# One more spilled unit per head, four operations for a head's sums, and neg masks made in pairs

## Chip, cores and metric

One Trainium2 chip, all 8 cores, each core with its own 768 rows of the output and no exchange between cores. The metric is the device time of the slowest core in microseconds.

## Reference

A graph attention layer with 8 heads, added to its input, and a layer norm. N = 6144 nodes, 512 features in, 64 out per head:

```python
h = einsum('ni,hif->hnf', x, W)
s1 = einsum('hnf,hf->hn', h, a1)
s2 = einsum('hnf,hf->hn', h, a2)
scores = leaky_relu(s1[:, :, None] + s2[:, None, :], negative_slope=0.2)
scores = where(adj[None] > 0, scores, -9e15)
att = softmax(scores, axis=-1)
out = einsum('hnm,hmf->hnf', att, h)          # then heads side by side: (6144, 512)
return layernorm(x + elu(out))
```

x is (6144, 512) float32, adj is (6144, 6144) int32 and sparse (about 1% ones).

## The kernel before

exp(leaky_relu(s1 + s2)) is exp(s1 + s2) where the sum is positive and exp(0.2 (s1 + s2)) where it isn't, so a head's sums over the neighbours are two masked sums, each of values that depend on the neighbour alone (exp(s2) h or exp(0.2 s2) h), scaled afterwards by a factor of the row. The masks are bytes read as 8 bit floats: `pos` (neighbour and sum positive) and `neg` (neighbour and sum not positive). TensorE multiplies the masks, 128 neighbours by 128 rows, with the values in two halves of 16 bits (high and low, 2 x 65 = 130 columns: 64 features and the denominator).

**Projection stage.** 48 tiles m of 128 nodes. SP's queue loads x in 24 chunks and adj in 48 tiles (five slots; `load_adj(m)` waits until tile m - 5 is turned into bytes). ScalarE and VectorE split x into halves; TensorE makes h (L856) and the scores (L841, L843); VectorE weighs a tile with exp(0.2 s2) out of PSUM into the float32 buffer `big` (`weigh_neg`, L547, six buffers) and subtracts the high half (`low_neg`, L553). `to_bytes` (L519) turns adj into the bytes of `near`, at a pace that `bytes_made(m)` sets. Tiles 24 to 39 are also stored from `big` to the DRAM tensor `weighed_rows` (`spill`, L276), ten tiles behind the loads. ScalarE and VectorE make the first signs and four steps of masks in this stage.

**Attention stage.** 8 heads h of 12 steps g (s = 12 h + g), four tiles each; two steps make a unit of eight tiles, whose pos values `vp` are made once per head and unit. On VectorE the order of step s is written out by hand:

```python
pos_mask(s)                               # L584, waits for TensorE's step s-4 and both engines' signs
...                                       # left over to_bytes; at even s: join(u) L602, if not spilled
signs(s + 1)                              # L565, one tile of four; ScalarE makes the other three (L422)
weigh_pos(u)                              # L612, even s
gather(h - 1, 0); neg_mask(s); gather(h - 1, 1)
low_pos(u - 1)                            # L618, even s
join_sums(h - 1)                          # one step after gather
```

A unit's values in float32 come back from the halves in `vn` by `join`, or, where they were spilled (tiles 24 to 39, two of six units), from DRAM by SP's `load_unit` (L289). ScalarE makes the high half (`high_pos`, L433). `pos` and `neg` are rings of four steps, `sign` of two. TensorE's step s (L902) waits for `vp_ready`, `masks_ready` and, from head 2 on, for the accumulators of head h - 2 to be read.

A head's sums: when TensorE's last step of the head is done, ScalarE copies the two neg accumulators out of PSUM into `sums` (`copy_neg`, L442, 390 columns each), and VectorE adds the pos accumulators times `ratio` row by row in six operations of 130 columns (`gather`, L627); this stands at step 1 of the next head (at step 2 for head 0). `join_sums` (L636, L639) adds low and high halves into `total`, which GpSimd divides (`divide`: L350, L352, L354). The tail of the last head, elu, layer norm and a check of the denominators follow, with the division on VectorE.

Of the kernel before, what the change touches and what calls it, by code (L numbers as in the profile page):

```python
# [3 lines left out]
def build(nc, x_c, x_own, adj_own, adj_t, w, a1, a2, out):  # L4
# [13 lines left out]
    ALU = mybir.AluOpType  # L18
# [4 lines left out]
    P = 128  # L23
# [3 lines left out]
    H, F = a1.shape  # L27
# [3 lines left out]
    PAIR = 2 * F1  # L31
# [9 lines left out]
    SIGNS, RING = 2, 4  # L41
    U_AHEAD = 2
    BIGS = 6
    SPILL_FROM, SPILL_TO = 24, 40
    ASLOTS = 5
    S_LEAD = 2
    LEAD_EVERY = 4
# [24 lines left out]
    with keep:  # L72
# [4 lines left out]
        with ExitStack() as ph:  # L77
            def sem(name):
                return ph.enter_context(nc.semaphore(name))
# [78 lines left out]
            def acc_bank(h, half, side):  # L158

                return (ACC_BANKS * h + 2 * half + side) % 8  # L160
# [26 lines left out]
            joined, weighed, vp_high, vp_ready = sem("joined"), sem("weighed"), sem("vp_high"), sem("vp_ready")  # L187
            sign_act, sign_dve = sem("sign_act"), sem("sign_dve")
            pos_ready, masks_ready, masks_used = sem("pos_ready"), sem("masks_ready"), sem("masks_used")
            neg_copied, acc_read, total_ready = sem("neg_copied"), sem("acc_read"), sem("total_ready")  # L190
            den_ready, rden_ready = sem("den_ready"), sem("rden_ready")
            att_ready, min_ready, exp_ready = sem("att_ready"), sem("min_ready"), sem("exp_ready")
            own_loaded, pos_added, z_ready = sem("own_loaded"), sem("pos_added"), sem("z_ready")
# [10 lines left out]

            EARLY_AT, EARLY_EVERY = S1_AT + 12, 4
            SPILL_LAG = 10
            assert EARLY_AT + RING * EARLY_EVERY + 1 < MT

            def bytes_made(m):

                return 0 if m < XS else (min(m, 28) - XS + 1) * 5 // 4 + max(m - 28, 0) * 2 // 3

            def read_at(h):

                return 2 if h == 0 else 1

            def early(m):

# [30 lines left out]
            def _(sp):  # L249
# [7 lines left out]
                def load_adj(m):  # L257

                    if m >= ASLOTS:
                        sp.wait_ge(near_ready, m - ASLOTS + 1)  # L260
                    sp.dma_start(adj_in(m), adj_t[m * P:(m + 1) * P, :]).then_inc(adj_loaded[m % ASLOTS], 16)
# [50 lines left out]
                        load_row(0)  # L312
                late = TPC * CHUNKS - SPILL_LAG
                for m in range(bytes_made(TPC * (CHUNKS - 1)), MT):
                    if late < SPILL_TO:
                        spill(late)
                        late += 1
                    if m == MT - 1:
                        for u in range(SPILL_FROM // UT, SPILL_TO // UT):
                            load_unit(u)  # L320
                    load_adj(m)
                load_row(1)
                for u in range(SPILL_TO // UT, UNITS):
                    if u >= 2 * UPH - 1 and (u + 1) % UPH == 0 and u + 1 < UNITS:
# [14 lines left out]
            @block.gpsimd  # L339
            def _(pool):  # L340
                nc.gpsimd.memset(ident[:], 0.0).then_inc(ident_zero, 1)
                pool.wait_ge(ident_zero, 1)
                nc.gpsimd.affine_select(out=ident[:], in_=ident[:], compare_op=ALU.not_equal, fill=1.0, base=0,
                                        pattern=[[-1, P]], channel_multiplier=1).then_inc(ident_ready, 1)
                nc.gpsimd.memset(minus_half[:], -0.5).then_inc(consts, 1)
                nc.gpsimd.memset(minus_one[:], -1.0).then_inc(consts, 1)
                def divide(h):

                    pool.wait_ge(total_ready, h + 1)
                    nc.gpsimd.tensor_scalar_max(den[:], total[:, h % 2, :, F], TINY).then_inc(den_ready, 1)  # L350
                    pool.wait_ge(den_ready, h + 1)
                    nc.gpsimd.tensor_tensor(rden[:], den[:], minus_one[:], ALU.pow).then_inc(rden_ready, 1)  # L352
                    pool.wait_ge(rden_ready, h + 1)
                    nc.gpsimd.tensor_tensor(att[:, :, h, :], total[:, h % 2, :, 0:F],  # L354
                                            rden[:][:, :, None].broadcast_to([P, J, F]), ALU.mult).then_inc(att_ready, 1)


                pool.wait_ge(s2_max_ready, 1)
                nc.gpsimd.partition_all_reduce(c_max[:], s2_max[:], P, RMAX).then_inc(c_ready, 1)
                pool.wait_ge(consts, 2)  # L360
                for h in range(H - 1):
                    divide(h)
                for half, tiles in enumerate(ROW_HALVES):
                    at = slice(tiles[0], tiles[-1] + 1)
                    pool.wait_ge(eps_added, half + 1)
                    nc.gpsimd.tensor_tensor(rstd[:, at], spread[:, at], minus_half[:, at], ALU.pow).then_inc(pow_ready, 1)
                pool.wait_ge(fail_ready, 1)
                nc.gpsimd.partition_all_reduce(fail_all[:], fail[:], P, RMAX).then_inc(fail_max, 1)

            @block.scalar  # L370
            def _(act):
# [60 lines left out]
                        act.wait_ge(masks_used, UPS * (u - XS + 1))  # L432
                    nc.scalar.mul(vp[:, slot_of(u), :, 0:F1], unit_big(u), 1.0 / LOW).then_inc(vp_high, 1)  # L433

                def copy_neg(h):
                    act.wait_ge(masks_used, (h + 1) * GROUPS)
                    if h >= 1:
                        act.wait_ge(total_ready, h)
                    else:
                        act.wait_ge(near_ready, MT)  # L440
                    for half, rows in enumerate(ROW_HALVES):
                        nc.scalar.copy(sums[:, rows[0]:rows[-1] + 1, :].rearrange("p j c -> p (j c)"),  # L442
                                       psum[:, acc_bank(h, half, 1), 0:len(rows) * PAIR]).then_inc(neg_copied, 1)

                def take_exp(part):

                    act.wait_ge(att_ready, TAIL[part].stop)
# [41 lines left out]
                for s in range(RING, STEPS):  # L489
                    u = s // UPS + U_AHEAD  # L490
                    if s % UPS == UPS - 1 and u < UNITS:
                        high_pos(u)
                    if s + SIGNS < STEPS:
                        signs(s + SIGNS)
                    h, g = divmod(s, GROUPS)
                    if h >= 1 and g == read_at(h - 1) - 1:
                        copy_neg(h - 1)
                take_exp(0)
                copy_neg(H - 1)
                take_exp(1)  # L500
                for half, tiles in enumerate(ROW_HALVES):

# [6 lines left out]
            def _(dve):  # L509
# [78 lines left out]
                def neg_mask(s):  # L588
                    dve.wait_ge(pos_ready, s + 1)
                    nc.vector.tensor_scalar(words(neg, s % RING), words(pos, s % RING), NEG_SHIFT, POS * EACH_BYTE,  # L590
                                            ALU.logical_shift_right, ALU.bitwise_and).then_inc(masks_ready, 1)

                def join(u):

                    h, tiles = unit_tiles(u)
                    dve.wait_ge(vn_low, min(tiles.stop, MT))
                    if u >= BIGS:
                        dve.wait_ge(vp_ready, u - BIGS + 1)
                    else:
                        dve.wait_ge(spilled[unit_slot(u)], 16 * spills_of(unit_slot(u), MT))  # L600
                        dve.wait_ge(vn_low, MT - BIGS + u + 1)
                    nc.vector.scalar_tensor_tensor(out=unit_big(u), in0=vn[:, tiles, h, 0:F1], scalar=LOW, in1=vn[:, tiles, h, F1:PAIR],  # L602
                                                   op0=ALU.mult, op1=ALU.add).then_inc(joined, 1)
# [14 lines left out]
                    nc.vector.scalar_tensor_tensor(out=vp[:, slot_of(u), :, F1:PAIR], in0=vp[:, slot_of(u), :, 0:F1], scalar=-LOW,  # L618
                                                   in1=unit_big(u), op0=ALU.mult, op1=ALU.add).then_inc(vp_ready, 1)

                def gather(h, half):

                    dve.wait_ge(neg_copied, 2 * h + half + 1)
                    if h == 0 and half == 0:
                        dve.wait_ge(ratio_ready, 1)
                    for j in ROW_HALVES[half]:
                        last = nc.vector.scalar_tensor_tensor(out=sums[:, j, :], in0=acc_of(h, j, 0), scalar=ratio[:, h, j:j + 1],  # L627
                                                              in1=sums[:, j, :], op0=ALU.mult, op1=ALU.add)
                    last.then_inc(acc_read, 1)

                def join_sums(h):

# [115 lines left out]
                for s in range(RING, STEPS):  # L748
                    u = s // UPS + U_AHEAD
                    made = u < UNITS  # L750
                    h, g = divmod(s, GROUPS)
                    pos_mask(s)
                    for m in range(min(bytes_made(MT - 1) + 2 * (s - RING), MT), min(bytes_made(MT - 1) + 2 * (s - RING + 1), MT)):
                        to_bytes(m)
                    if made and s % UPS == 0 and not is_spilled(u):
                        join(u)
                    if s + 1 < STEPS:
                        signs(s + 1)
                    if made and s % UPS == 0:
                        weigh_pos(u)  # L760
                    if h >= 1 and g == read_at(h - 1):
                        gather(h - 1, 0)
                    neg_mask(s)
                    if h >= 1 and g == read_at(h - 1):
                        gather(h - 1, 1)
                    if s > RING and s % UPS == 0 and u - 1 < UNITS:
                        low_pos(u - 1)
                    if h >= 1 and g == read_at(h - 1) + 1:
                        join_sums(h - 1)
                for j in range(J):  # L770
                    add_pos(0, j)
                add_exp(0)

                for half in range(2):
                    gather(H - 1, half)
                take_stats(0, 0)
                join_sums(H - 1)
                take_stats(0, 1)
# [353 lines left out]
```

## Time and profile before

| | us |
|---|---|
| median of 3 runs | 461.24 (460.73 to 480.44) |
| the profiled execution | 461.53 |
| its span, slowest core (core 0) | 458.7 |
| spans of the 8 cores | 455.0 to 458.7 |
| PE, DVE, ACT, POOL busy | 409.8, 424.6, 355.5, 27.5 |

The profile is one execution, on its slowest core. PE is TensorE's matmuls, DVE is VectorE, ACT is ScalarE, POOL is GpSimd, SPq the queue that issues DMAs. In a timeline each line is an instruction, or several of a kind in a row: start, busy time, engine, line of the kernel, operation, output and input; in brackets the idle time before it and what ended it. The busy times of neighbours overlap a little, so the distance between starts tells what an instruction costs its engine.

### The profile page before, as it was taken

Reading aid. Unit: us, or ns where it says so; the run is one execution under the profiler, and the core shown is the slowest. Engines: PE = TensorE matmul, PEld = TensorE weight load, DVE = VectorE, ACT = ScalarE, POOL = GpSimd, SP = SyncE. Lnnn points to the kernel's source line nnn. Section 1 sums busy time; section 2 is a strip of 40 time slices with the busy share of each in tenths; the row PEclk is TensorE's granted clock in tenths of the full one; section 3 lists DMA queues with packets and bytes.
Section 4 is the critical chain, followed back from the end, with each engine's and each line's share of the span. In section 5 each row is a group of like instructions: output and inputs, shape, how many; then the busy total and the mean of one; then the engine's idle time right before and its main releaser. Section 6 shows DMA issues by size and latency. Waiting matters only on the chain.

```text
span 458.7 us, 13442 instructions; the slowest of 8 cores (455.0 to 458.7 us)
## 1 busy us (share of the span) xinstructions
PE 409.8 (89%) x5569; PEld 330.1 (72%) x5569; DVE 424.6 (93%) x786; ACT 355.5 (78%) x529; POOL 27.5 (6%) x33
## 2 busy tenths in 40 slices
PE   2779999999999999999999999999989989989900
PEld 1234444444444698989989989989989989989900
DVE  3778999999996999999999999999999999999991
ACT  4134455677775578999999999999999999999720
POOL 0000000000000000030020020020020020020010
PEclk9889999999999999999999999999999999999955
DMA  7677999978984213111351102002102102000003
GB/s 174 216 227 225 281 301 310 313 242 259 318 268 134 47 38 82 37 25 26 81 118 26 37 8 44 36 5 47 38 1 49 36 1 50 4 1 1 4 0 143
DMA packets 38499, 48.79 MB, mean 106 GB/s; under 512 B 24560, under 2 KB 24608, under 8 KB 38432
## 3 DMA queue, kind: packets, MB, share of 16 engines
q1 hardware_dynamic: 38432, 47.87, 35.7%
q8 instruction: 45, 0.74, 0.7%
q14 instruction: 22, 0.18, 0.1%
HBM read 42.01 MB, written 5.86 MB: 104 GB/s over the span
## 4 chain that ended last, share of the span: by engine, by line
DVE 51%; PE 32%; issue 7%; ACT 4%; DMA 2%; POOLq 1%; DVEq 1%; SPq 1%; POOL 0%
PE psum L856 23%; DVE pos L584 15%; DVE sign L565 9%; PE psum L902 7%; DVE neg L590 6%; DVE ring L618 5%; DVE big L602 4%; ACT sign L422 4%; DVE work L627 3%; DMA vn<-in_a 2%; DVE big L612 2%; DVE ring L514 1%; DVE big L547 1%; POOLq L77 1%; DVE near L519 1%
## 5 line engine op out<-in xcount | busy, mean ns | idle before, releaser
L422 ACT ACTIVATE sign<-s_b,s2p 128x768 int8<-128x768 f32 x294 | 250.9, 923 | 9.0 <-DVE pos L584 8.9
L902 PE MATMUL psum<-ring,pos 128*128 128x130 f16 x2304 | 162.8, 219 | 10.8 <-DVE neg L590 8.4
L902 PE MATMUL psum<-vn,neg 128*128 128x130 f16 x2304 | 161.9, 220 | 0.0
L902 PEld LDWEIGHTS psum<-ring,pos 128*128 128x128 fp8e4 x2304 | 137.8, 97 | 18.4 <-issue 15.8
L856 PE MATMUL psum<-w_hl,ring 128*128 128x512 f16 x576 | 135.8, 388 | 12.8 <-DVE ring L514 11.3
L902 PEld LDWEIGHTS psum<-vn,neg 128*128 128x128 fp8e4 x2304 | 138.2, 98 | 0.0
L856 PEld LDWEIGHTS psum<-w_hl,ring 128*128 128x128 f16 x576 | 54.1, 99 | 74.7 <-ACT ring L384 11.7
L584 DVE SCALAR_TENSOR_TENSOR pos<-sign,near 128x768 uint32<-128x768 uint32 x96 | 91.4, 952 | 0.5 <-ACT sign L422 0.5
L565 DVE TENSOR_SCALAR sign<-s_b,s2p 128x768 uint8<-128x768 f32 x90 | 58.0, 644 | 0.0
L590 DVE TENSOR_SCALAR neg<-pos 128x768 uint32<-128x768 uint32 x96 | 52.4, 546 | 0.0
L404 ACT ACTIVATE vn<-big 128x520 f16<-128x520 f32 x48 | 30.8, 642 | 25.2 <-DVE big L547 25.0
L384 ACT ACTIVATE ring<-vn 128x512 f16<-128x512 f32 x48 | 29.9, 624 | 26.3 <-PE psum L856 17.2
L514 DVE SCALAR_TENSOR_TENSOR ring<-vn,ring 128x512 f16<-128x512 f32 x48 | 32.8, 682 | 4.5 <-ACT ring L384 4.4
L433 ACT ACTIVATE ring<-big 128x520 f16<-128x520 f32 x48 | 30.6, 638 | 4.2 <-DVE big L612 4.2
L618 DVE SCALAR_TENSOR_TENSOR ring<-ring,big 128x520 f16<-128x520 f16 x48 | 32.8, 685 | 0.8 <-ACT ring L433 0.7
L553 DVE SCALAR_TENSOR_TENSOR vn<-vn,big 128x520 f16<-128x520 f16 x48 | 33.1, 689 | 0.0
L547 DVE TENSOR_TENSOR big<-psum,e_neg 128x512 f32<-128x512 f32 x48 | 32.7, 681 | 0.4 <-ACT e_neg L390 0.4
L612 DVE SCALAR_TENSOR_TENSOR big<-big,e_pos 128x520 f32<-128x520 f32 x48 | 32.8, 685 | 0.1
L602 DVE SCALAR_TENSOR_TENSOR big<-vn 128x520 f32<-128x520 f16 x32 | 21.9, 685 | 0.0
L841 PEld LDWEIGHTS psum<-wa_hl,ring 128*128 128x128 f16 x192 | 13.6, 96 | 6.8 <-ACT ring L384 1.8
L841 PE MATMUL psum<-wa_hl,ring 128*128 128x32 f16 x192 | 15.3, 177 | 1.6 <-DVE ring L514 1.6
L350 POOL TENSOR_SCALAR den<-work 128x6 f32<-128x6 f32 x7 | 2.4, 344 | 237.8 <-DVE work L636 237.8
(68 smaller groups left out, 169.9 us busy)
## 6 DMA issues: line engine op xcount, KB each, us to landing
vn<-in_x_c SPq DMA_DIRECT2D x24, 512.0 KB, 6.1
work<-in_adj_t SPq DMA_DIRECT2D x20, 384.0 KB, 6.0
adj_more<-in_adj_t SPq DMA_DIRECT2D x18, 384.0 KB, 6.4
weighed_rows<-big SPq DMA_DIRECT2D x16, 260.0 KB, 6.9
big<-weighed_rows SPq DMA_DIRECT2D x16, 260.0 KB, 3.1
s_b<-in_adj_t SPq DMA_DIRECT2D x10, 384.0 KB, 6.0
s_b<-s_rows SPq DMA_DIRECT2D x8, 384.0 KB, 3.6
vn<-in_x_own SPq DMA_DIRECT2D x6, 256.0 KB, 5.3
```

The lines of the kernel that those rows point to most:

```text
L422: last = nc.scalar.activation(sign[:, s % SIGNS, t, :], s1_b[:, h % 2, :], ACT.Sign, bias=s2p[:, 0, g * G + t, h:h + 1])
L514: nc.vector.scalar_tensor_tensor(out=x_hl[:, m % XS, 1], in0=x_in[:, c % XIN, :, t * P:(t + 1) * P], scalar=X_UP, in1=x_hl[:, m % XS, 0], ...
L547: nc.vector.tensor_tensor(tile_big(m)[:, :, 0:F], psum[:, h_bank(m), :].rearrange("p (h f) -> p h f", f=F), e_neg[:, m, :][:, :, None].bro ...
L553: nc.vector.scalar_tensor_tensor(out=vn[:, m, :, F1:PAIR], in0=vn[:, m, :, 0:F1], scalar=-LOW, in1=tile_big(m), op0=ALU.mult, op1=ALU.add) ...
L565: last = nc.vector.tensor_scalar(sign[:, s % SIGNS, t, :].bitcast(u8), s1_b[:, h % 2, :], s2p[:, 1, g * G + t, h:h + 1], float(BOTH), ALU. ...
L584: nc.vector.scalar_tensor_tensor(out=words(pos, s % RING), in0=words(sign, s % SIGNS), scalar=POS * EACH_BYTE, in1=near_words(s), op0=ALU. ...
L590: nc.vector.tensor_scalar(words(neg, s % RING), words(pos, s % RING), NEG_SHIFT, POS * EACH_BYTE, ALU.logical_shift_right, ALU.bitwise_and ...
L602: nc.vector.scalar_tensor_tensor(out=unit_big(u), in0=vn[:, tiles, h, 0:F1], scalar=LOW, in1=vn[:, tiles, h, F1:PAIR], op0=ALU.mult, op1=A ...
L612: nc.vector.scalar_tensor_tensor(out=unit_big(u), in0=unit_big(u), scalar=POS_TOP * LOW / S_UP, in1=e_pos[:, tiles, h][:, :, None].broadca ...
L618: nc.vector.scalar_tensor_tensor(out=vp[:, slot_of(u), :, F1:PAIR], in0=vp[:, slot_of(u), :, 0:F1], scalar=-LOW, in1=unit_big(u), op0=ALU. ...
L856: last = nc.tensor.matmul(psum[:, h_bank(m), :], x_hl[:, m % XS, xh, k, :], w_hl[:, wh, k, :], start=k == 0 and n == 0, stop=k == KT - 1 a ...
L902: last = nc.tensor.matmul(acc_of(h, j, side), mask[:, s % RING, t, j * P:(j + 1) * P].bitcast(f8), values, start=first and j == rows[0], s ...
```

## The change

Four things change. (1) `SPILL_TO` goes from 40 to 48, so tiles 24 to 47 are stored and three of six units per head are loaded instead of joined; adj is turned into bytes a little faster in the projection stage, and at its end SP issues two stores per adj load, then the rest of the stores, then the loads of units 3 to 5. (2) `copy_neg` on ScalarE goes; `gather` is four operations on VectorE, all 390 columns: pos accumulators of each half times `ratio`, then neg accumulators added. It stands at step 3, right behind the pos mask, and waits for TensorE itself. `join_sums` stands at step 4. (3) The neg masks of steps s - 1 and s are made by one operation at odd s. (4) On GpSimd the multiply of head h - 1 (`take_att`) is split from its reciprocal and waits for the pos mask of step 3 of head h + 1.

```diff
-    SPILL_FROM, SPILL_TO = 24, 40
+    SPILL_FROM, SPILL_TO = 24, 48
+            GATHER_AT = 3
             def bytes_made(m):
-                return 0 if m < XS else (min(m, 28) - XS + 1) * 5 // 4 + max(m - 28, 0) * 2 // 3
-            def read_at(h):
-                return 2 if h == 0 else 1
+                return 0 if m < XS else (min(m, 28) - XS + 1) * 27 // 20 + max(m - 28, 0) * 3 // 4
...
                 late = TPC * CHUNKS - SPILL_LAG
                 for m in range(bytes_made(TPC * (CHUNKS - 1)), MT):
-                    if late < SPILL_TO:
+                    for n in range(2):
                         spill(late)
                         late += 1
-                    if m == MT - 1:
-                        for u in range(SPILL_FROM // UT, SPILL_TO // UT):
-                            load_unit(u)
                     load_adj(m)
+                for m in range(late, SPILL_TO):
+                    spill(m)
+                for u in range(SPILL_FROM // UT, SPILL_TO // UT):
+                    load_unit(u)
                 load_row(1)
...
                     nc.gpsimd.tensor_tensor(rden[:], den[:], minus_one[:], ALU.pow).then_inc(rden_ready, 1)
+                def take_att(h):
                     pool.wait_ge(rden_ready, h + 1)
                     nc.gpsimd.tensor_tensor(att[:, :, h, :], total[:, h % 2, :, 0:F],
...
                 for h in range(H - 1):
+                    if h >= 1:
+                        pool.wait_ge(pos_ready, (h + 1) * GROUPS + GATHER_AT + 1)
+                        take_att(h - 1)
                     divide(h)
+                take_att(H - 2)
...
-                def copy_neg(h):
-                    act.wait_ge(masks_used, (h + 1) * GROUPS)
...
+                def neg_masks(s):
+                    two = slice((s - 1) % RING, s % RING + 1)
+                    dve.wait_ge(pos_ready, s + 1)
+                    nc.vector.tensor_scalar(neg[:, two].rearrange("p r t n -> p (r t n)").bitcast(u32),
+                                            pos[:, two].rearrange("p r t n -> p (r t n)").bitcast(u32), NEG_SHIFT, POS * EACH_BYTE,
+                                            ALU.logical_shift_right, ALU.bitwise_and).then_inc(masks_ready, 2)
...
-                def gather(h, half):
-                    dve.wait_ge(neg_copied, 2 * h + half + 1)
-                    if h == 0 and half == 0:
+                def gather(h):
+                    dve.wait_ge(masks_used, (h + 1) * GROUPS)
+                    if h == 0:
                         dve.wait_ge(ratio_ready, 1)
-                    for j in ROW_HALVES[half]:
-                        last = nc.vector.scalar_tensor_tensor(out=sums[:, j, :], in0=acc_of(h, j, 0), scalar=ratio[:, h, j:j + 1],
-                                                              in1=sums[:, j, :], op0=ALU.mult, op1=ALU.add)
-                    last.then_inc(acc_read, 1)
+                    for half, rows in enumerate(ROW_HALVES):
+                        at, wide = slice(rows[0], rows[-1] + 1), len(rows) * PAIR
+                        nc.vector.tensor_tensor(sums[:, at, :],
+                                                psum[:, acc_bank(h, half, 0), 0:wide].rearrange("p (j c) -> p j c", j=len(rows)),
+                                                ratio[:, h, at][:, :, None].broadcast_to([P, len(rows), PAIR]), ALU.mult).then_inc(scaled, 1)
+                    for half, rows in enumerate(ROW_HALVES):
+                        at, wide = slice(rows[0], rows[-1] + 1), len(rows) * PAIR
+                        dve.wait_ge(scaled, 2 * h + half + 1)
+                        nc.vector.tensor_tensor(sums[:, at, :],
+                                                psum[:, acc_bank(h, half, 1), 0:wide].rearrange("p (j c) -> p j c", j=len(rows)),
+                                                sums[:, at, :], ALU.add).then_inc(acc_read, 1)
...
                     pos_mask(s)
+                    if h >= 1 and g == GATHER_AT:
+                        gather(h - 1)
...
-                    if h >= 1 and g == read_at(h - 1):
-                        gather(h - 1, 0)
-                    neg_mask(s)
-                    if h >= 1 and g == read_at(h - 1):
-                        gather(h - 1, 1)
+                    if s % UPS == UPS - 1:
+                        neg_masks(s)
                     if s > RING and s % UPS == 0 and u - 1 < UNITS:
                         low_pos(u - 1)
-                    if h >= 1 and g == read_at(h - 1) + 1:
+                    if h >= 1 and g == GATHER_AT + 1:
                         join_sums(h - 1)
```

## Rows read from the trace of the kernel before

**Rows 1.** The page's busy time of each engine, with its share of the span.
```profile
PE 409.8 (89%) x5569; PEld 330.1 (72%) x5569; DVE 424.6 (93%) x786; ACT 355.5 (78%) x529; POOL 27.5 (6%) x33
```
**Rows 2.** Stretches: length, busy PE, PEld, DVE, ACT, POOL, granted clock, DMA share, GB/s.
```profile
57.00:146.00 89.00, 89.00 (x641) 43.72 (x639) 82.22 (x159) 61.23 (x128) 0.00 (x0) 1.00 0.87 278
146.00:154.00 8.00, 7.90 (x41) 3.39 (x37) 7.61 (x17) 4.73 (x11) 0.40 (x1) 1.00 0.01 3
...
270.00:305.00 35.00, 33.82 (x580) 32.87 (x578) 34.97 (x61) 34.17 (x45) 3.40 (x4) 1.00 0.12 29
```
**Rows 3.** Timeline of DVE around the gather in head 3, its second half again in head 4.
```profile
262.62 0.54 DVE L590 TENSOR_SCALAR neg<-pos 128x768 uint32<-128x768 uint32 x1
263.09 0.85 DVE L627 SCALAR_TENSOR_TENSOR work<-psum,ratio,work 128x130 f32<-128x130 f32 x3
263.88 0.94 DVE L584 SCALAR_TENSOR_TENSOR pos<-sign,near 128x768 uint32<-128x768 uint32 x1
264.74 0.60 DVE L565 TENSOR_SCALAR sign<-s_b,s2p 128x768 uint8<-128x768 f32 x1
265.27 0.68 DVE L612 SCALAR_TENSOR_TENSOR big<-big,e_pos 128x520 f32<-128x520 f32 x1
265.88 0.54 DVE L590 TENSOR_SCALAR neg<-pos 128x768 uint32<-128x768 uint32 x1
266.35 0.68 DVE L618 SCALAR_TENSOR_TENSOR ring<-ring,big 128x520 f16<-128x520 f16 x1
266.96 0.55 DVE L636 SCALAR_TENSOR_TENSOR work<-work 128x390 f32<-128x390 f32 x1
...
267.65 0.96 DVE L584 SCALAR_TENSOR_TENSOR pos<-sign,near 128x768 uint32<-128x768 uint32 x1
...
270.39 1.18 DVE L565 TENSOR_SCALAR sign<-s_b,s2p 128x768 uint8<-128x768 f32 x1
...
298.10 0.85 DVE L627 SCALAR_TENSOR_TENSOR work<-psum,ratio,work 128x130 f32<-128x130 f32 x3
```
**Rows 4.** Waits of PE: total us, times, longest.
```profile
PE psum L902 <- DVE neg L590: 8.4, 29, 0.4
```
**Rows 5.** Timeline of PE: one wait early on, then the last head.
```profile
173.13 0.85 PE L902 MATMUL psum<-ring,pos 128*128 128x130 f16 x12 [1.13 <-issue]
...
406.59 0.85 PE L902 MATMUL psum<-ring,pos 128*128 128x130 f16 x12 [0.36 <-DVE neg L590]
...
418.39 0.84 PE L902 MATMUL psum<-ring,pos 128*128 128x130 f16 x12
...
434.09 0.84 PE L902 MATMUL psum<-vn,neg 128*128 128x130 f16 x12
```
**Rows 6.** Timeline of ACT in head 3.
```profile
284.70 0.64 ACT L433 ACTIVATE ring<-big 128x520 f16<-128x520 f32 x1
285.29 5.07 ACT L422 ACTIVATE sign<-s_b,s2p 128x768 int8<-128x768 f32 x6
```
**Rows 7.** Groups of DVE instructions: busy us, mean ns, idle before.
```profile
L547 DVE TENSOR_TENSOR big<-psum,e_neg 128x512 f32<-128x512 f32 x48 | 32.7, 681 | 0.4 <-ACT e_neg L390 0.4
```
**Rows 8.** Timeline of POOL, the multiply of a division.
```profile
269.90 1.26 POOL L354 TENSOR_TENSOR vn<-work,rden 128x384 f32<-128x384 f32 x1
```
**Rows 9.** Timeline of DVE between the two stages.
```profile
153.00 0.68 DVE L547 TENSOR_TENSOR big<-psum,e_neg 128x512 f32<-128x512 f32 x1
...
160.59 1.31 DVE L612 SCALAR_TENSOR_TENSOR big<-big,e_pos 128x520 f32<-128x520 f32 x2
...
163.24 0.95 DVE L584 SCALAR_TENSOR_TENSOR pos<-sign,near 128x768 uint32<-128x768 uint32 x1
```
**Rows 10.** Timeline of DVE, the last head's gather.
```profile
435.50 1.64 DVE L627 SCALAR_TENSOR_TENSOR work<-psum,ratio,work 128x130 f32<-128x130 f32 x6
```
**Rows 11.** From issue to landing: the 16 stores (L276), then the 16 unit loads (L289).
```profile
DMA to landing us min/median/max: 4.0/6.9/8.2
...
DMA to landing us min/median/max: 2.8/3.1/4.7
```

More of the change, by code:

```diff
@@ L189, in build @@
             pos_ready, masks_ready, masks_used = sem("pos_ready"), sem("masks_ready"), sem("masks_used")
-            neg_copied, acc_read, total_ready = sem("neg_copied"), sem("acc_read"), sem("total_ready")
+            scaled, acc_read, total_ready = sem("scaled"), sem("acc_read"), sem("total_ready")
             den_ready, rden_ready = sem("den_ready"), sem("rden_ready")
@@ L433, in high_pos @@
                     nc.scalar.mul(vp[:, slot_of(u), :, 0:F1], unit_big(u), 1.0 / LOW).then_inc(vp_high, 1)
-                def copy_neg(h):
-                    act.wait_ge(masks_used, (h + 1) * GROUPS)
[L437 to L443, printed above, removed]
                 def take_exp(part):
@@ L495, in _ @@
                     h, g = divmod(s, GROUPS)
-                    if h >= 1 and g == read_at(h - 1) - 1:
-                        copy_neg(h - 1)
                 take_exp(0)
-                copy_neg(H - 1)
                 take_exp(1)
@@ L772, in _ @@
                 add_exp(0)
-                for half in range(2):
-                    gather(H - 1, half)
+                gather(H - 1)
                 take_stats(0, 0)
```

## The prediction, made before the changed kernel ran

> **What bounds the kernel now.** I read the busy table first [rows 1]: VectorE 93%, TensorE 89%, ScalarE 78%. Averages over stages with different limits say little, so the stretches come next [rows 2]. From 57 to 146 us TensorE is busy all of 89.00 us and VectorE 82.22: the projection stage is TensorE's, and VectorE has 6.8 us to spare there. From 270 to 305 us, one head of the attention stage, VectorE is busy 34.97 of 35.00 us and TensorE 33.82. The timeline of VectorE shows why [rows 3]: its instructions follow each other without a gap, so the distance between starts is what each costs: neg mask 0.47, pos mask 0.86 to 0.87, sign 0.53, weigh or low half 0.61, three gather operations 0.79, the joining of the sums with its small copy 0.69. The second half of the gather returns after 298.10 - 263.09 = 35.01 us: a head's period. TensorE pays for it in 29 waits for a neg mask, 8.4 us together [rows 4], some four a head, just behind the gather (0.36 us in the row at 406.59 [rows 5]). What TensorE itself needs is (434.09 - 418.39) / 23 = 0.683 us for each group of 12 matmuls, 2.73 us a step of 48, 32.8 us a head. ScalarE needs 5.07 for six signs, less the 0.09 by which neighbours overlap, and 0.59 for a high half [rows 6]: at most 33.4 a head, plus its two copies. So VectorE is the bound by 35.0 against 33.4 and 32.8: three engines within 7%, and a gain on VectorE is capped near 1.6 us a head.
>
> **Per head, from head 1 on.** Removed: one join of six units (the unit at tiles 40 to 47), the form of the weigh row, 0.61. The neg masks: 12 x 0.47 = 5.64 become 6 of double length. From pos (768 words in 0.87) and neg (768 words in 0.47) the fixed part comes out at 0.07 and the neg mask's words at half of pos's price, so a double one is 0.80 + 0.07 = 0.87, 6 x 0.87 = 5.22: saves 0.42. The gather: six operations, 1.57, become four on 390 columns. The nearest rows are the sums' join, 390 columns, 0.55 busy, and the weighing of a PSUM bank with a broadcast second operand, 512 columns, 681 ns [rows 3, 7]; with the 0.07 overlap that is 0.48, and at most 0.61, each. I take 0.48 (same width): 1.90, costs 0.33 (bound 0.87). The adds wait for a scaling one operation back, which hides.
>
> The GpSimd division: its multiply runs at 269.90 for 1.26 us [rows 8], and the sign beside it takes 1.18 instead of 0.60, 0.58 more [rows 3]. After the change the multiply of the previous head is released by the pos mask ahead of the gather, so it lies beside 1.90 us of gather. Whether a PSUM-reading operation is stretched no row shows: bounds 0 and 0.58. I take 0, since the stretched operation is of the kind with half the price per word, from SBUF, and the gather's are not. By the Trainium skill, SBUF — State Buffer, "Who interferes with whom", a VectorE instruction with at most one SBUF input and outside the two-port modes does not contend with GpSimd; no row shows that case.
>
> Period: 35.01 - 0.61 - 0.42 + 0.33 - 0.58 = 33.73 us. The ScalarE copies go (off the path now). Is something else late at 33.73? ScalarE, at up to 33.4, is close; its slack of two sign buffers covers the order within the head (I followed it step by step; the tightest place is the pos mask of group 3, about 0.7 us). TensorE: the neg masks of groups 2 and 3 now come after pos, gather and sign, so it waits 1.3 us there in one piece, which is part of the VectorE-bound period, not added. Group 3's pos mask already waits for the last step of the head before (a ring of four), so the gather's own new wait on the same count is met. That wait stands ahead of everything queued on VectorE, and costs nothing for that reason.
>
> **Path to the last head.** VectorE has no gap from the loop's first pos mask, 163.24 [rows 9], until the neg mask that releases TensorE at 406.59 [rows 5]; I count what changes on it. Four byte conversions fewer (six are left to the loop now, two then), each 0.47: -1.88. They move into the projection stage, into its 6.8 us of slack. Seven joins: -4.27. 83 single neg masks become 42 double ones: 39.0 - 36.5 = -2.5. Seven gathers: +2.3. Six stretched operations: -3.5. And since the masks come in pairs, TensorE's step waits also for low half, pos mask and sign of the step behind: +0.61 + 0.87 + 0.53 = +2.0. Sum -7.8: step 86 starts at 398.8. After it the old order needed 434.93 - 406.59 = 28.3 (434.93 is the end of the last group, 434.09 + 0.84 [rows 5]); the new one waits for one more pair of masks (5.58 of VectorE work) and then runs eight steps of 2.73 and a tail of 0.14: 27.6, -0.8. TensorE ends at 426.4.
>
> **The end.** Before, two copies and six operations reach from TensorE's end to 435.50 + 1.64 - 0.07 = 437.07 [rows 10], 2.14; then four operations right behind it, 2.0: -0.1. The rest of the tail is unchanged.
>
> **The start, and the DMAs.** Eight more tiles are stored and a third unit is loaded per head. In the projection stage DMA is at 0.87, and 0.01 after 146 us [rows 2]; stores of tiles 40 and 41 and the four earlier adjacency tiles fall into the former, the rest into the quiet. On SP's queue the order is now stores, the last adjacency load among them, then the three unit loads. Unit 3's load waits for the store of tile 45, which is weighed at 153.00 + 0.68 [rows 9]. Stores land in 4.0 to 8.2 us, loads in 2.8 to 4.7 [rows 11]. I take the quickest store and the median load, since the channel is quiet then: 153.8 + 4.0 + 3.1 = 160.9; the operation that needs it is the second of the pair at 160.59, at 161.2 [rows 9]. Just in time: 0. With the median store, 6.9, it is 2.6 us late, with the slowest 3.9, and all of it would stand on VectorE's path. Unit 4 is needed at 165, unit 5 at 170: not late. The first join needs tile 42's store, issued near 142.6 and used at 150.88: 8 us of room. The other seven spilled units have tens of us. The first pair also reaches TensorE some 1.8 us later than neg mask 4 did, but VectorE's position decides from head 1 on.
>
> **Sum.** -7.8 - 0.8 - 0.1 = -8.7. The profiled execution took 461.53 us (span 458.7), 0.3 above the median of the runs shown, so 452.8, 1.8% below the median of 461.24. This measurement tells 2% from nothing, and the forecast lies just inside: 452.0 is the line.
>
> **Rivals.** (a) The round trip through DRAM at the start is late, by 2.6 to 3.9: 455.4 to 456.7. For: median landing 6.9. Against: the medians are from a loaded stretch. (b) The GpSimd multiply stretches a gather operation after all: +0.58 six times, 456.3. (c) PSUM operands are dearer: up to 0.13 more on 28 operations, +3.6, 456.4. By the Trainium skill, VectorE: DVE Perf Modes, the TRN2 errata table, a PSUM source costs 120 cycles fixed against 58 from SBUF. The trace speaks against: 681 ns for 512 columns from PSUM, 0.68 to 0.69 for 520 from SBUF [rows 3, 7]. (d) ScalarE takes the bound: with hand-offs of 0.1 a step its head is 34.2, +0.47 six times, 455.6. (e) Slower: the double neg mask runs at the full price of a word, 1.67 instead of 0.87, on VectorE's path 46 times: 452.8 + 37 = 490. It decides from 0.87 + 8.7 / 46 = 1.06 us per double mask on. Against: the form is the same, contiguous words, one source. (f) What VectorE saves is given back by TensorE: starved in one piece of 1.3 us a head instead of four short ones, it is granted less than full clock for a while; no change, 461. Against: the wait of 1.13 us ahead of 173.13 [rows 5] left the granted clock of the heads at 1.00 as the row of 270 to 305 has it [rows 2].
>
> **Chances.** Forecast 0.62, (a) 0.12, (b) 0.06, (c) 0.04, (d) 0.09, (e) 0.04, (f) 0.03. Below 452.0 I put 0.29, all of it the forecast case with terms a little better. Range 450.5 to 456.8: it takes in (a), (b), (c), (d), and on the low side a gather that costs no more than before (-2.3).
>
> **What would show it.** VectorE's period from gather to gather 33.7; gather operations of 0.55 busy; double neg mask 0.94 busy; no sign of 1.18 except after the last division; TensorE waits once per head, some 1.3 us; no VectorE wait at the fourth weigh. Wrong it is if VectorE waits for ScalarE's signs or for the unit loads.

## The result, and the profile after

| | us |
|---|---|
| median of the runs after | 453.27 (452.97 to 453.53) |
| median of the runs before beside them | 461.24 |
| ratio | 0.983, 95% interval 0.981 to 0.9849 |
| the profiled execution, its span (core 0) | 453.12, 449.9 |
| spans of the 8 cores | 446.2 to 449.9 |

The kernel is 1.7% faster, 8.0 us. The forecast was 452.8, 1.8% below the kernel before. Runs and cores of a die that ran at a lower clock, as in the run of 480.44, are left out of every median, ratio and stage below.

The busy line of the page after, to hold against [rows 1]:

```profile
PE 405.7 (90%) x5569; PEld 330.2 (73%) x5569; DVE 415.8 (92%) x716; ACT 346.8 (77%) x513; POOL 26.6 (6%) x33
```

VectorE does 8.8 us less and TensorE's busy time falls by 4.1 with the same 5569 matmuls. Shares hardly move, so they say little here. The stretches do (columns as in [rows 2]); the last one is now one head:

```profile
57.00:146.00 89.00, 88.81 (x638) 43.43 (x637) 82.82 (x163) 59.70 (x125) 0.00 (x0) 1.00 0.88 283
146.00:154.00 8.00, 7.39 (x39) 3.30 (x37) 7.83 (x16) 5.19 (x12) 0.40 (x1) 1.00 0.40 128
...
266.70:300.40 33.70, 33.03 (x579) 32.77 (x577) 33.66 (x52) 33.13 (x43) 3.17 (x4) 1.00 0.17 38
```

VectorE is busy 33.66 of 33.70 us: still the bound, with ScalarE at 33.13 and TensorE at 33.03 half a microsecond behind it. The timeline of VectorE around one gather, and the gather of the next head, answers to [rows 3]:

```profile
225.34 0.95 DVE L576 SCALAR_TENSOR_TENSOR pos<-sign,near 128x768 uint32<-128x768 uint32 x1
226.21 1.02 DVE L628 TENSOR_TENSOR work<-psum,ratio 128x390 f32<-128x390 f32 x2
227.16 1.02 DVE L634 TENSOR_TENSOR work<-psum,work 128x390 f32<-128x390 f32 x2
228.10 0.61 DVE L557 TENSOR_SCALAR sign<-s_b,s2p 128x768 uint8<-128x768 f32 x1
228.63 0.95 DVE L589 TENSOR_SCALAR neg<-pos 128x1536 uint32<-128x1536 uint32 x1
229.50 0.95 DVE L576 SCALAR_TENSOR_TENSOR pos<-sign,near 128x768 uint32<-128x768 uint32 x1
...
259.95 1.03 DVE L628 TENSOR_TENSOR work<-psum,ratio 128x390 f32<-128x390 f32 x2
...
404.63 1.18 DVE L557 TENSOR_SCALAR sign<-s_b,s2p 128x768 uint8<-128x768 f32 x1
```

Read the distances between starts. Gather 228.10 - 226.21 = 1.89 (forecast 1.90), double neg mask 229.50 - 228.63 = 0.87 (forecast 0.87), period 259.95 - 226.21 = 33.74 (forecast 33.73). The stretched sign of 1.18, one a head before, is left only after the last division. GpSimd's multiply lies beside the gather:

```profile
226.37 0.83 POOL L355 TENSOR_TENSOR vn<-work,rden 128x384 f32<-128x384 f32 x1 [24.57 <-DVE pos L576]
```

TensorE's waits in the attention stage, then its timeline at the first pair of masks and in the last head (to [rows 4, 5]):

```profile
PE psum L907 <- DVE neg L589: 3.8, 6, 0.7
PE psum L907 <- issue: 3.4, 2, 2.8
```

```profile
167.73 1.46 PE L907 MATMUL psum<-ring,pos 128*128 128x130 f16 x12 [2.82 <-issue]
168.99 1.50 PE L907 MATMUL psum<-vn,neg 128*128 128x130 f16 x12
...
398.40 0.84 PE L907 MATMUL psum<-ring,pos 128*128 128x130 f16 x12 [0.68 <-DVE neg L589]
...
425.16 0.84 PE L907 MATMUL psum<-vn,neg 128*128 128x130 f16 x12
```

The 29 short waits are now 6, one in each head from the third on. And the start of the stage on VectorE, with its only wait for a DMA ([rows 9]):

```profile
159.87 0.70 DVE L612 SCALAR_TENSOR_TENSOR big<-big,e_pos 128x520 f32<-128x520 f32 x1
160.83 0.70 DVE L612 SCALAR_TENSOR_TENSOR big<-big,e_pos 128x520 f32<-128x520 f32 x1 [0.26 <-DMA big<-weighed_rows]
161.45 1.50 DVE L618 SCALAR_TENSOR_TENSOR ring<-ring,big 128x520 f16<-128x520 f16 x2
162.87 0.95 DVE L576 SCALAR_TENSOR_TENSOR pos<-sign,near 128x768 uint32<-128x768 uint32 x1
```

**Where the 8.4 us between the two profiled executions are.** I cut each into four: up to TensorE's first masked matmul (154.50 before, 153.77 after); from there to the start of its last group, which I call the stage (434.09 - 154.50 = 279.59 before, 425.16 - 153.77 = 271.39 after); the tail to the end of the span (24.6, 24.7); and what lies outside the span (461.53 - 458.7 = 2.8, 453.12 - 449.9 = 3.2). The stage gives -8.2, the start -0.7, the tail +0.1, the outside +0.4. The stage is the quantity to compare: before it is 279.6 on all eight cores, after 271.0 on six and 271.4 and 271.6 on the other two, while the first part varies from core to core by 4 us in one execution. All experiments below are read by it.

### The profile page after: what moved, and what is told of

It is laid out like the page before. It is cut to its first block and busy times, and to the rows that moved or that the text cites. A ratio compares the mean times of both kernels' runs of the same rounds, so it can differ in the third digit from the quotient of the medians.

```text
span 449.9 us, 13421 instructions; the slowest of 8 cores (446.2 to 449.9 us)
## 1 busy us (share of the span) xinstructions
PE 405.7 (90%) x5569; PEld 330.2 (73%) x5569; DVE 415.8 (92%) x716; ACT 346.8 (77%) x513; POOL 26.6 (6%) x33
## 5 line engine op out<-in xcount | busy, mean ns | idle before, releaser
L907 PEld LDWEIGHTS psum<-ring,pos 128*128 128x128 fp8e4 x2304 | 139.7, 97 | 9.5 <-issue 8.7
L557 DVE TENSOR_SCALAR sign<-s_b,s2p 128x768 uint8<-128x768 f32 x90 | 55.7, 619 | 0.0
L589 DVE TENSOR_SCALAR neg<-pos 128x1536 uint32<-128x1536 uint32 x46 | 43.8, 953 | 0.1
L539 DVE TENSOR_TENSOR big<-psum,e_neg 128x512 f32<-128x512 f32 x48 | 32.8, 684 | 0.4 <-ACT e_neg L395 0.4
L602 DVE SCALAR_TENSOR_TENSOR big<-vn 128x520 f32<-128x520 f16 x24 | 16.6, 693 | 0.0
L355 POOL TENSOR_TENSOR vn<-work,rden 128x384 f32<-128x384 f32 x7 | 6.4, 915 | 149.1 <-DVE pos L576 149.1
```

Of the source, the lines that this page charges most:

```text
L539: nc.vector.tensor_tensor(tile_big(m)[:, :, 0:F], psum[:, h_bank(m), :].rearrange("p (h f) -> p h f", f=F), e_neg[:, m, :][:, :, None].bro ...
L557: last = nc.vector.tensor_scalar(sign[:, s % SIGNS, t, :].bitcast(u8), s1_b[:, h % 2, :], s2p[:, 1, g * G + t, h:h + 1], float(BOTH), ALU. ...
L589: nc.vector.tensor_scalar(neg[:, two].rearrange("p r t n -> p (r t n)").bitcast(u32), pos[:, two].rearrange("p r t n -> p (r t n)").bitcas ...
L907: last = nc.tensor.matmul(acc_of(h, j, side), mask[:, s % RING, t, j * P:(j + 1) * P].bitcast(f8), values, start=first and j == rows[0], s ...
```

## The experiments

Every edit is made to the changed kernel. The stage is read core by core from the timeline of TensorE, and the period is the distance from gather to gather. Without the late load of unit 3 the changed kernel has 271.0.

**1. Single neg masks.**

```diff
-                    if s % UPS == UPS - 1:
-                        neg_masks(s)
+                    neg_mask(s)
```

> The changed kernel with a neg mask of its own at every step (the third part undone). VectorE then pays 12 x 0.47 instead of 6 x 0.87 us per head, +0.42. Theory A (what VectorE saves by pairs is mostly given back, because TensorE's even step waits for the odd step's pos mask): VectorE stands 2.9 us later by the last head, but the last head no longer waits for pairs, -2.3: 453.3 + 0.6 = 453.9. Theory B (a VectorE-bound kernel pays all that VectorE pays): +2.9, 456.2.

Measured: 452.64 and 453.97 in the two runs compared, ratio 0.9818 (0.9793 to 0.9843). The period is 34.15, 0.42 longer as computed, but the stage only 271.5, 0.5 longer, where 6 x 0.42 is 2.5. So the pairs' saving on VectorE is real and most of it, 2.0 by this count, is given back where a step waits for its partner's masks. Theory A. The 2.0 is a difference and not read off a row: TensorE's wait in the last head stands one step later here, at step 87, behind the gather (core 0).

```profile
399.32 0.84 PE L906 MATMUL psum<-ring,pos 128*128 128x130 f16 x12 [0.96 <-DVE neg L582]
```

**2. Only two units of six from DRAM.**

```diff
-    SPILL_FROM, SPILL_TO = 24, 48
+    SPILL_FROM, SPILL_TO = 24, 40
```

(with no store from tile 40 on)

> The changed kernel with tiles 24 to 39 stored as before (unit 5 of each head joined again), the rest of the change kept. Theory A (each join is 0.61 us on VectorE's path, seven times up to the last head, less 0.3 to 0.4 at the start where unit 3's load was late): +3.9, 457.2, period per head 34.34. Theory B (the period is held by ScalarE or TensorE near 33.7 and a join is half covered): +2 or less, below 455.5.

Measured: median 457.35, ratio 0.9903 (0.9887 to 0.9918). Period 34.33, stage 275.9: 4.85 longer, which is eight joins of 0.61, not the seven expected. The timeline of TensorE in the last head says why: it waits there twice, and the second wait stands behind the eighth join.

```profile
399.51 0.85 PE L908 MATMUL psum<-ring,pos 128*128 128x130 f16 x12 [1.15 <-DVE neg L590]
...
411.22 0.85 PE L908 MATMUL psum<-ring,pos 128*128 128x130 f16 x12 [0.50 <-DVE neg L590]
```

Theory A, one join larger: of the whole gain of 8.6 in the stage the spilled unit is more than half.

**3. The division in one piece,** right behind the sums' join, as before.

```diff
-                        take_att(h - 1)
                     divide(h)
+                    take_att(h)
```

> The changed kernel with GpSimd's multiply right behind its reciprocal again instead of beside the gather (the fourth part undone). Theory A (the multiply holds a VectorE operation up by 0.57 us wherever it meets one that reads both operands or two words at a time from SBUF, and none in the gather): six times 0.57, +3.4, 456.7, with a sign of 1.18 us or a pos mask of 1.5 in each head. Theory B (the stretch falls into slack): 453.3.

Measured: median 455.81, ratio 0.988 (0.9862 to 0.9899); stage 274.4, +3.4, on six cores (275.2 and 275.9 on the two where unit 3's load was late again), period 34.31. VectorE and GpSimd in head 2:

```profile
224.76 1.02 DVE L625 TENSOR_TENSOR work<-psum,ratio 128x390 f32<-128x390 f32 x2
225.71 1.01 DVE L631 TENSOR_TENSOR work<-psum,work 128x390 f32<-128x390 f32 x2
...
232.23 0.61 DVE L554 TENSOR_SCALAR sign<-s_b,s2p 128x768 uint8<-128x768 f32 x1
...
234.50 1.19 DVE L554 TENSOR_SCALAR sign<-s_b,s2p 128x768 uint8<-128x768 f32 x1
```

```profile
233.83 1.44 POOL L355 TENSOR_TENSOR vn<-work,rden 128x384 f32<-128x384 f32 x1
```

The stretched sign is back beside the multiply (1.19 for 0.61, 0.58 six times is 3.5), and the multiply itself takes 1.44 beside the sign against 0.83 beside the gather. The gather takes 1.02 and 1.01 here with GpSimd idle, and 1.02 and 1.02 in the changed kernel with the multiply beside it: no stretch at all. Theory A.

**4. The neg copies back on ScalarE,** with the six old operations on VectorE, at the new place.

```diff
+                    if h >= 1 and g == GATHER_AT - 2:
+                        copy_neg(h - 1)
...
+                            last = nc.vector.scalar_tensor_tensor(out=sums[:, j, :], in0=acc_of(h, j, 0), scalar=ratio[:, h, j:j + 1],
+                                                                  in1=sums[:, j, :], op0=ALU.mult, op1=ALU.add)
```

> The changed kernel with the old sums: ScalarE copies both neg accumulators (now behind the signs of step 1) and VectorE needs six operations of 130 columns at step 3 (the second part undone, except for its place). VectorE's head falls by 0.33 to 33.4; ScalarE's rises by 0.8 to about 33.9. Theory A (ScalarE then becomes the bound): period 33.9, 454.5, with VectorE waiting for signs. Theory B (VectorE stays the bound alone): period 33.4, 451.0.

Measured: 451.23, 452.29 and 452.7 in the runs compared; ratio 0.9791 (0.9771 to 0.9812). Stage 270.3, 0.7 shorter, on five of cores 0 to 5, with a period of 33.67; 271.2 on core 1, where unit 3's load was 0.5 late, with 33.71. VectorE now waits for ScalarE once a head, and ScalarE is busy without a break, on all six cores (waits of VectorE, its timeline, then the stretch of 200 to 300 us, core 1):

```profile
DVE pos L589 <- ACT sign L427: 2.5, 8, 1.0
```

```profile
258.13 0.96 DVE L589 SCALAR_TENSOR_TENSOR pos<-sign,near 128x768 uint32<-128x768 uint32 x1 [0.21 <-ACT sign L427]
259.01 1.65 DVE L641 SCALAR_TENSOR_TENSOR work<-psum,ratio,work 128x130 f32<-128x130 f32 x6
```

```profile
200.00:300.00 100.00, 98.04 (x1711) 97.25 (x1709) 99.24 (x159) 100.00 (x131) 8.78 (x10) 1.00 0.24 52
```

The mechanism is A's, ScalarE as the bound; its size isn't: at 33.7 and not 33.9 a head it costs nothing against VectorE's own 33.7. Taking the copies off ScalarE, the second of the four changes, therefore bought nothing in this kernel by itself and cost up to 0.7 in the stage; with them ScalarE and VectorE are level. Of the 0.7, the period's difference gives 0.4 in six heads; the rest isn't settled.

Taken back one at a time, the parts give 4.85, 3.4, 0.5 and -0.7: 8.05 of the stage's 8.6, though effects of this kind need not add up. The four byte conversions that moved out of the stage (-1.88 in the forecast) had no experiment of their own.

**5. The first six steps with single neg masks,** so that TensorE isn't starved at the first pair.

```diff
+                    if s < RING + UPS:
+                        neg_mask(s)
+                    elif s % UPS == UPS - 1:
```

> The changed kernel, except that the neg masks of steps 4 and 5 are made singly, so that TensorE isn't left without a mask for 2.8 us near 165 us and isn't granted less clock for the 2.5 us behind it (0.50 from 168 to 170 us in the profile). Theory A (VectorE's position decides from head 1 on, so TensorE's hole and slow stretch are covered): hole of 0.7 us or less, granted clock 1.00 throughout, and the time the same, 453.3 (+0.07). Theory B (the hole and the slow matmuls stand on the path): -2.8 for the hole and -1.3 for the slow stretch, about 449.5.

Measured: median 453.52, ratio 0.9827 (0.9809 to 0.9845); stage 271.0 on six cores, 271.4 and 271.6 on two. TensorE's longest wait of this kind falls from 2.8 to 1.2 us (more than the 0.7 expected), and its granted clock in 154 to 200 us is 1.00 on all eight cores where the changed kernel has 0.96 on seven. The time doesn't change. Theory A: the hole is covered, since VectorE's position decides.

**6. The unit loads in reverse order,** so that unit 3's comes last of three.

```diff
-                for u in range(SPILL_FROM // UT, SPILL_TO // UT):
+                for u in reversed(range(SPILL_FROM // UT, SPILL_TO // UT)):
                     load_unit(u)
```

> The changed kernel with the three unit loads between the stages issued last unit first, so that unit 3, the first to be used, comes third. It then waits for tile 47's store (about 157.7) and two issues, and lands near 164 instead of 160.8. Theory A (a late unit 3 stands on VectorE's path in full, as the rival on the DRAM round trip has it): VectorE waits about 3.2 us for it before the fourth weigh, and the time rises by 2.2 to 3.2 to 455.5 to 456.5. Theory B (TensorE has four steps of masks, so the wait is covered): VectorE waits, but the time stays at 453.3.

Measured: median 458.05, ratio 0.9917 (0.99 to 0.9933); stage 274.8 to 277.3. Core 6:

```profile
167.03 0.70 DVE L612 SCALAR_TENSOR_TENSOR big<-big,e_pos 128x520 f32<-128x520 f32 x1 [3.85 <-DMA big<-weighed_rows]
```

```profile
PE psum L907 <- issue: 7.0, 2, 6.4
```

Direction as A, the size larger than its 2.2 to 3.2: VectorE waits 3.6 to 5.4 us on the eight cores, and the stage grows by 3.8 to 6.3. A late load at this place is paid for in full, and rival (a) of the prediction was a real danger, missed by little.

**7. A fourth unit from DRAM** (tiles 16 to 23 too; the join of unit 2 ahead of the loop goes).

```diff
-    SPILL_FROM, SPILL_TO = 24, 48
+    SPILL_FROM, SPILL_TO = 16, 48
```

> The changed kernel with tiles 16 to 47 stored: four of six units per head loaded and one more join less. VectorE's head is 33.12 by its sum, ScalarE's 33.1 to 33.4, TensorE's 32.8. Theory A (the next bound, ScalarE, is right behind): period 33.2 to 33.4, total -2.3 to -3.7 less what the start loses, 450 to 451.5. Theory B (eight more stores crowd the projection stage, DMA share 0.88, and x comes late): that stage grows by more than 3 us, no gain or slower than 453.3. Theory C (all of a join counts, seven times 0.61): 449.0.

Measured: median 453.71, ratio 0.9832 (0.9808 to 0.9855). The stage is shorter, 267.4 to 268.9, and the period 33.13, but it starts later: 153.5 on the mean of the cores and 155.9 on the last, against 152.5 and 153.8. Core 3:

```profile
57.00:146.00 89.00, 86.83 (x621) 42.19 (x620) 82.19 (x160) 60.17 (x125) 0.00 (x0) 1.00 0.96 306
...
200.00:300.00 100.00, 99.93 (x1755) 99.66 (x1753) 99.90 (x152) 99.69 (x128) 9.81 (x9) 1.00 0.29 62
```

In the attention stage all three engines are at 99.7% or more, and 33.13 is VectorE's own sum (33.12): it is still the bound, with ScalarE level at 99.69 of 100 and TensorE, which needs 32.8, close behind. So a whole join counts in the period, as theory C had it, and A's 33.2 to 33.4 is missed. In the projection stage the DMA share is 0.96 and TensorE, which bounds it, loses 2.17 us of 89 (0.2 to 2.5 on the eight cores, with shares of 0.91 to 0.96). That is theory B's cause at less than its size: the start moved by 1.0 on the mean and 2.1 on the last core, not by more than 3, and it was enough to take back the gain.

**8. As 7, with single neg masks in the first six steps and the last head.**

> The version that the runs so far point to: tiles 16 to 47 stored, neg masks single for steps 4 and 5 and in the last head (where TensorE, not VectorE, sets the end and waited 0.8 us for the pair of steps 2 and 3), pairs elsewhere. Theory A: 0.7 to 0.8 less than the run with tiles 16 to 47 stored, so 449.5 to 450.7. Theory B (single masks cost VectorE 0.07 a step pair and give nothing): the same as that run or 0.5 more.

Measured: median 454.55 (452.18 to 457.85), ratio 0.9856 (0.9823 to 0.989). The stage is 267.4 at the median core, where 7 has 268.4; the start is 154.0 on the mean, 0.5 later than in 7. So theory A's gain is there in the stage, and the total is no better than that of 7, as B had it.

**9. Single neg masks in the last head alone.**

```diff
+                    if s >= STEPS - GROUPS:
+                        neg_mask(s)
+                    elif s % UPS == UPS - 1:
```

> The changed kernel with single neg masks in the last head only (tiles 24 to 47 stored as in the change). Measured on TensorE from its first masked matmul to its last, where the changed kernel has 271.0 us. Theory A (in the last head TensorE sets the end, and there the pair of steps 2 and 3 makes it wait 0.8 us): 270.2, time 452.5. Theory B (it doesn't matter where the pairs are, only VectorE's sum): 271.0 to 271.1, time 453.3.

Measured: median 452.04 (451.09 to 452.8), ratio 0.9788 (0.9764 to 0.9811). Stage 270.05 on seven cores: 0.95 less, and TensorE has no wait left in its last head. This beats both kernels: 2.1% under the kernel before, and about 1 us under the changed one, which ran beside it (11), though the intervals of the two ratios overlap.

**10. As 8, at the projection's pace of before** (the factors of `bytes_made` and the order of the loads taken back, so that the loads go out ahead of the last adjacency tile).

> The combined version (tiles 16 to 47 stored, single masks for steps 4 and 5 and in the last head) with adj turned into bytes at the pace of before: 384 KB each of four adjacency tiles and 0.47 us of VectorE each move from the projection stage into the first head. Theory A (the projection stage of the combined version, DMA share 0.97, is held up by traffic): the stage ends 1 to 2 us earlier, the attention stage grows by up to 1.9, so the time is 452.5 to 454, about the same as without it. Theory B (the traffic isn't what holds it up, the order of stores on the queue is): the stage's end stays, and the time rises by 1.9.

Measured: median 454.17 (453.57 to 454.98), ratio 0.9837 (0.9814 to 0.9859). The start is back at 152.6 on the mean, 1.4 earlier, as theory A has it, but the stage is 271.7, 4.4 more where A had at most 1.9. Core 0 shows the reason, VectorE waiting for the load of unit 2 and then of unit 3, 3.9 us together (in 8 it waited 0.7 in all there); behind it six byte conversions are left to the loop instead of two, 0.47 each:

```profile
159.03 0.70 DVE L612 SCALAR_TENSOR_TENSOR big<-big,e_pos 128x520 f32<-128x520 f32 x1 [3.42 <-DMA big<-weighed_rows]
160.22 0.70 DVE L612 SCALAR_TENSOR_TENSOR big<-big,e_pos 128x520 f32<-128x520 f32 x1 [0.49 <-DMA big<-weighed_rows]
```

What this spares the projection stage, the attention stage pays. Pace and order of the loads were changed together, so the run doesn't tell which of them made unit 2's load late.

**11. The changed kernel once more,** beside 9 and 10.

> The changed kernel itself once more, on the chip of the two runs beside it, as their reference. 453.3 as before, 271.0 us from TensorE's first masked matmul to its last.

Measured: median 453.12 (452.11 to 453.36), ratio 0.9807 (0.9785 to 0.983). The stage is 271.0 on all eight cores, 8.6 less than before; the late load of 0.4 to 0.6 on two cores of the first profile is absent here.

## Why the prediction was right

**Bound and period.** As predicted: VectorE before and after, 35.01 to 33.74 against 33.73. Each term was taken alone: the join 0.60 (34.33 in experiment 2), the neg pairs 0.42 (34.15 in 1), the stretch 0.57 (34.31 in 3). The gather measured 1.89 against 1.90.

**GpSimd.** The value 0, chosen between 0 and 0.58, is shown by 3 against the changed kernel. Hence rival (b) is out. By the Trainium skill, SBUF — State Buffer, "Who interferes with whom", a VectorE instruction with at most one SBUF input outside the two-port modes doesn't contend with GpSimd; the gather's 1.02 beside the multiply and 1.02 without it agree.

**PSUM operands.** Two operations of 390 columns out of PSUM take 1.02 together, 0.47 from start to start; the sums' join from SBUF takes 0.55 alone and, less the overlap of 0.07, 0.48. Rival (c) is out. By the Trainium skill, VectorE: DVE Perf Modes, the TRN2 errata table, a PSUM source costs 120 cycles fixed against 58 from SBUF; no such difference shows here, 0.47 against 0.48 us.

**Path to the last head.** From the loop's first pos mask (162.87) to step 86 of TensorE (398.40) it is 235.53 us, where the prediction had 398.8 - 163.24 = 235.56. The +2.0 for the pair's release agrees with 1 (2.5 saved, 0.5 gained), which doesn't isolate it, as TensorE there waits at step 87. The -1.88 for the byte conversions rests on their count (six before, two after) and price alone.

**After it.** 426.00 - 398.40 = 27.60, forecast 27.6. The -0.8 of this part was made of more than the text said: the eighth join (0.61) lies in it, as experiment 2 showed, and the last head pays for its pairs, which 9 showed by taking them away for 0.95.

**The start.** Here two sizes were off and cancelled. The store of tile 45 landed in 2.0 us, not 4.0, and the load behind it went out at 156.0 instead of 157.8, held by the stores of tiles 46 and 47 on the queue (the last was issued at 155.4). It then took 4.9 us to land, not 3.1: the channel wasn't as quiet as I had assumed (DMA share 0.77 in 155 to 161 us on this core, and 0.40 in 146 to 154 us, where it had been 0.01 [rows 2]). Sum 160.9, as predicted, by luck; needed 0.6 earlier than predicted since VectorE was ahead: 0.26 late instead of 0. The verdict "just in time" rested on a margin that one chosen landing time could have turned, and 6 shows the price of missing it.

**The pairs.** The prediction put TensorE's wait for them at 1.3 us a head; it is 0.7. The forecast's own figures left less than 1.3, 33.73 - 32.8 = 0.9 a head. It was called part of a VectorE-bound period, so nothing in the sum hangs on it.

**ScalarE.** Rival (d) did not come true: 33.13 busy of 33.70. The price that I gave it, 34.2 with hand-offs, is refuted by 4, where ScalarE with its two copies still made 33.7, and by 7, where without them it kept up with 33.13. What the prediction didn't see is that the copies could have stayed: it counted them as off the path and the new gather as +0.33 a head, and 4 shows that this trade had nothing to buy.

**Rival (f).** TensorE starved in one piece of 0.7 us a head kept its clock at 1.00. The clock did fall, but at the first pair (below), where it is covered.

**The total.** 453.27 against 452.8. The stage gave 8.6 as forecast (-7.8 and -0.8) where the load was in time. The profiled execution lies 0.3 above the forecast (453.12): the late load on core 0, the slowest, +0.4, the time outside the span +0.4 and the tail +0.2, on which the forecast had assumed none and none and -0.1, against a start that came 0.7 earlier. None of these but the first is the change's doing for certain, since the start varies by 4 us from core to core.

## What to carry to other kernels

Where one engine's instructions follow each other without a gap, the distances between starts in its timeline price an edit to a few hundredths of a microsecond, and multiplying them by the heads gave the sum here; what such a count misses sits at the seams: the first item after a stage change, and the last period, where a batch's release time counts once more. Batch operations in the steady part and leave the last period unbatched. A unit moved from computing to DRAM pays until the stage that must store it is itself full of DMA: the third unit bought 4.85 us, the fourth 2.2 to 3.6 in the stage (2.6 at the median core) and nothing in the total. Take each part of a change back by itself: one of the four here did nothing for the time.

## What the runs showed of the hardware

A hole of 2.82 us on TensorE at 164.9 was followed by a lower granted clock (stretches of core 0, columns as above, clock third from the end):

```profile
166.00:168.00 2.00, 0.27 (x3) 0.30 (x4) 2.00 (x4) 2.00 (x4) 0.00 (x0) 0.79 0.61 166
168.00:170.00 2.00, 2.00 (x22) 2.00 (x20) 2.00 (x4) 2.00 (x3) 0.00 (x0) 0.50 0.75 148
170.00:172.00 2.00, 2.00 (x33) 2.00 (x32) 2.00 (x4) 2.00 (x4) 0.00 (x0) 0.86 0.31 53
```

0.50 is the level of 1.2 GHz, and the two groups of 12 matmuls in it took 1.46 and 1.50 us instead of 0.85. After the hole of 1.13 us in the kernel before [rows 5], and of 1.2 in experiment 5, the clock stayed at 1.00. The length of the hole alone doesn't decide: in experiment 11 it is 2.46 to 2.47 us on all eight cores, and the clock stayed at 1.00 on four of them (cores 0, 2, 4 and 6) and fell to about 0.50 on the other four. Cores 0 and 1:

```profile
168.00:170.00 2.00, 2.00 (x39) 2.00 (x37) 2.00 (x4) 2.00 (x4) 0.00 (x0) 1.00 0.65 132
...
168.00:170.00 2.00, 2.00 (x26) 2.00 (x24) 2.00 (x4) 2.00 (x3) 0.00 (x0) 0.64 0.62 144
170.00:172.00 2.00, 2.00 (x21) 2.00 (x20) 2.00 (x4) 2.00 (x4) 0.00 (x0) 0.51 0.19 38
```

The stage is 271.0 on all eight, so the slow matmuls cost nothing where VectorE's position decides. Why four cores fell and four didn't is open.

The multiply on GpSimd is the mirror of the sign on VectorE: beside a sign that reads SBUF it took 1.26 [rows 8] to 1.44, beside the gather 0.83. The sign took 1.18 to 1.19 there instead of 0.61, the gather 1.02 for two operations with the multiply beside it and without. The overlap cost both engines, and placing it elsewhere removed the cost from both.
